# Identity matmuls in three waits of TensorE, and batch-norm statistics gathered at other tiles

## The diff under test

`PART`, the number of blocks that the early aggregation takes, becomes 64 for layer 0 and 84 for layers 1 and 2, and in layer 0 it is issued at step 72 of the loop, not at 88. Three times TensorE multiplies the identity by an identity, 256 columns wide in fp32, into a PSUM bank that nobody reads before it is overwritten: 8 times after the two weight transposes, 7 times ahead of layer 2, and 5 times ahead of the last stage's first transpose.

```diff
-    PART = 76
+    PART = (64, 84, 84)
+    WARM = (8, 7, 5)
...
             def gather_first(l):
 
-                both = stats[:, PART - 1, :].rearrange("p (a c) -> p c a", a=2)
-                dve.wait_ge(stl[l], PART)
-                link(nc.vector.bn_aggr(agg[:], stats[:, 0:PART, :].rearrange("p a c -> p (a c)")))
-                nc.vector.memset(both[:, 0, :], PART * HC / 2.0)
+                n = PART[l]
+                both = stats[:, n - 1, :].rearrange("p (a c) -> p c a", a=2)
+                dve.wait_ge(stl[l], n)
+                link(nc.vector.bn_aggr(agg[:], stats[:, 0:n, :].rearrange("p a c -> p (a c)")))
+                nc.vector.memset(both[:, 0, :], n * HC / 2.0)
...
-                if j == PART + 12:
+                if j == PART[0] + 8:
                     gather_first(0)
...
-                link(nc.vector.bn_aggr(agg[:], stats[:, PART - 1:NH, :].rearrange("p a c -> p (a c)")))
+                link(nc.vector.bn_aggr(agg[:], stats[:, PART[l] - 1:NH, :].rearrange("p a c -> p (a c)")))
...
-                halves_in_two(dve, lambda q, s: stat(l, q, q, hr[l]), PART, lambda: gather_first(l))
+                halves_in_two(dve, lambda q, s: stat(l, q, q, hr[l]), PART[l], lambda: gather_first(l))
...
+            def keep_warm(n, bank):
+
+                for _ in range(n):
+                    nc.tensor.matmul(ps[:, bank, 0:2 * P].rearrange("p (a c) -> p a c", a=2), ident[:],
+                                     ident[:].unsqueeze(1).to_broadcast([P, 2, P]), start=True, stop=True)
+
+            keep_warm(WARM[0], XBANK[1])
             pe.wait_ge(w12_ok, 1)
 
             for l, W, WS in ((1, W1T, W1S), (2, W2T, W2S)):
+                if l == 2:
+                    keep_warm(WARM[1], 6)
                 pe.wait_ge(wsc_ok, l)
...
+                if isinstance(q, int) and q == 0:
+                    keep_warm(WARM[2], 6)
                 pe.wait_ge(y_ready, q + 1)
```

More of the change, by code:

```diff
@@ L996, in gather_first @@
             def gather_first(l):
-                both = stats[:, PART - 1, :].rearrange("p (a c) -> p c a", a=2)
-                dve.wait_ge(stl[l], PART)
-                link(nc.vector.bn_aggr(agg[:], stats[:, 0:PART, :].rearrange("p a c -> p (a c)")))
-                nc.vector.memset(both[:, 0, :], PART * HC / 2.0)
+                n = PART[l]
[3 more added lines that the diff above has]
+                nc.vector.memset(both[:, 0, :], n * HC / 2.0)
                 nc.vector.tensor_copy(both[:, 1, :], agg[:, 0:1].to_broadcast([P, 2]))
-                nc.vector.tensor_scalar(both[:, 2, :], agg[:, 1:2].to_broadcast([P, 2]), PART * HC / 2.0, None,
+                nc.vector.tensor_scalar(both[:, 2, :], agg[:, 1:2].to_broadcast([P, 2]), n * HC / 2.0, None,
                                         ALU.mult).then_inc(part_ok, 1)
```

## The computation

```python
def _bn(h, gamma, beta):
    mu = jnp.mean(h, axis=0)
    var = jnp.var(h, axis=0)
    return (h - mu) * jax.lax.rsqrt(var + BN_EPS) * gamma + beta
...
sums = jax.ops.segment_sum(edge_attr, src, num_segments=n)
cnt = jax.ops.segment_sum(jnp.ones((edge_attr.shape[0],), edge_attr.dtype), src, num_segments=n)
v_e = sums / jnp.maximum(cnt, 1.0)[:, None]
out = jnp.concatenate([x, v_e, u[batch]], axis=1)
for W, b, g, bt in ((W0, b0, g0, bt0), (W1, b1, g1, bt1), (W2, b2, g2, bt2)):
    out = jax.nn.relu(out @ W.T + b)
    out = _bn(out, g, bt)
...
x = _layernorm(x + out, axis=-1)
```

## Where the time went without the edit

| what | value |
|---|---|
| median of 3 runs | 827.3 us |
| the profiled execution | 829.36 us |
| its span | 827.2 us |
| TensorE matmuls (PE) | 748.0 us, 90% |
| VectorE (DVE) | 676.8 us, 82% |
| ScalarE (ACT) | 531.7 us, 64% |
| GpSimd (POOL) | 343.8 us, 42% |
| mean granted clock of TensorE | 0.952 |

### One profiled run, no edit

The page is one execution under the profiler, slowest core; times in us unless marked ns, Lnnn a source line. Parts: engine busy times, 40 slices in busy tenths (PEclk is TensorE's granted clock), DMA queues, the critical chain, the costliest instruction groups (busy, mean ns, idle before and its releaser), DMA issues. The chain is left out here.

```text
span 827.2 us, 17239 instructions
## 1 busy us (share of the span) xinstructions
PE 748.0 (90%) x4008; PEld 523.8 (63%) x4008; DVE 676.8 (82%) x2329; ACT 531.7 (64%) x985; POOL 343.8 (42%) x679
## 2 busy tenths in 40 slices
PE   5895999999999499999998799989999899999980
PEld 3574888888888378888886444434444566666650
DVE  7764888898985079999998788886888699999992
ACT  2232555555456347777764588866778599999992
POOL 1665677767777624444443100000000154554541
PEclk9887999999999789999998899998999999999996
DMA  8999788887536477777754300000000399999972
GB/s 282 324 307 299 227 285 255 265 251 242 153 103 187 127 235 236 221 233 223 233 175 144 109 0 0 0 0 0 0 0 0 104 308 323 320 331 322 321 272 104
DMA packets 71326, 155.54 MB, mean 188 GB/s; under 512 B 10470, under 2 KB 11454, under 8 KB 71284
## 3 DMA queue, kind: packets, MB, share of 16 engines
q1 hardware_dynamic: 65012, 142.14, 54.5%
q0 software_dynamic: 6272, 12.91, 4.8%
HBM read 90.32 MB, written 64.39 MB: 187 GB/s over the span
## 5 line engine op out<-in xcount | busy, mean ns | idle before, releaser
L577 POOL DMA_INDIRECT edge_table<-rows,posI x196 | 188.9, 964 | 93.8 <-issue 63.3
L994 DVE BATCH_NORM_STATS2 stats<-h (+1 forms) x288 | 195.3, 690 | 32.3 <-ACT h L785 31.6
L1320 PE MATMUL ps<-h,oneh 128*128 (+1 forms) x384 | 170.5, 606 | 7.4 <-DVE oneh L1039 7.4
L785 ACT ACTIVATE h<-ps,bias 128x512 f32 (+1 forms) x192 | 131.9, 687 | 41.8 <-PE ps L1320 35.0
L868 DVE CUSTOM_DVE_ANT_0 junk<-ohh,ps 128x392 bf16<-128x392 bf16 x196 | 109.7, 559 | 47.1 <-PE ps L1175 46.0
L1320 PEld LDWEIGHTS ps<-h,oneh 128*128 128x128 f32 x384 | 74.3, 195 | 99.9 <-issue 95.9
L606 POOL TENSOR_TENSOR h<-h,xr 128x512 f32<-128x512 f32 x58 | 73.8, 1273 | 104.2 <-ACT xr L747 90.2
L1343 PEld LDWEIGHTS ps<-ident,stage 128*128 128x128 f32 (+1 forms) x592 | 76.7, 193 | 44.2 <-ACT stage L796 25.2
L623 POOL TENSOR_TENSOR oneh<-oneh 128x8 f32<-128x8 f32 (+1 forms) x49 | 10.2, 209 | 197.4 <-DVE oneh L1071 190.8
L1343 PE MATMUL ps<-ident,stage 128*128 128x128 f32 (+1 forms) x592 | 81.2, 281 | 2.5 <-ACT stage L796 2.4
L1335 PE MATMUL ps<-h,ident 128*128 (+2 forms) x138 | 72.9, 610 | 9.1 <-ACT h L810 6.9
(11 more groups left out here) (162 smaller groups left out, 1337.4 us busy)
## 6 DMA issues: line engine op xcount, KB each, us to landing
xr<-in_x SPq DMA_DIRECT2D x100, 256.0 KB, 5.7
h<-in_x SPq DMA_DIRECT2D x90, 256.0 KB, 4.0
out<-h SPq DMA_DIRECT2D x90, 256.0 KB, 4.3
edge_table<-zero SPq DMA_DIRECT2D x28, 790.1 KB, 11.3
tabr<-edge_table SPq DMA_DIRECT2D x65, 258.0 KB, 3.2
er<-in_edge_attr SPq DMA_DIRECT2D x24, 512.0 KB, 5.3
h<-edge_table SPq DMA_DIRECT2D x33, 258.0 KB, 3.3
edge_table<-zero SPq DMA_DIRECT2D x2, 1580.2 KB, 13.1
```

The costliest lines, as they stand in the source:

```text
L577: pool.indirect_dma_start(out=table[:, :], out_offset=bass.IndirectOffsetOnAxis(ap=posI[0:tp(t), t:t + 1], axis=0), in_=rows[0:tp(t), b % ...
L785: nc.scalar.activation(hcol(q), ps[:, s, 0:HT * pn], ACT.Relu, bias=bias[:, l:l + 1]).then_inc(hr[l], 1)
L994: nc.vector.bn_stats(dst, hcol(q)).then_inc(stl[l], 1)
L1320: nc.tensor.matmul(ps[:, s, 0:HT * pn], WS, hcol(q), start=True, stop=True).then_inc(mm[l], 1)
```

## On the chip

About level: a run takes 0.37% less time than it did.

| | before | after |
|---|---|---|
| median | 826.98 us (820.13 to 835.28, 20 runs) | 822.81 us (819.13 to 828.95, 20 runs) |
| span of the profiled execution | 827.2 us | 818.5 us |
| mean granted clock | 0.952 | 0.967 |

The ratio is 0.9963, with a 95% interval of 0.9945 to 0.9982: 3.1 us faster, between 1.5 and 4.5. It compares fast executions alone, without two slow ones of the kernel before (833.02 and 835.28 us), which is part of why it is less than the 4.2 us between the two medians of the table. Single executions of either kernel scatter over about 10 to 15 us, so one pair of traces says less about the total than about its parts. The 8.7 us between the two spans is more than the change brings.

A forecast was written before the change was run, and what follows sets the result against it. TensorE was taken to bound both layer loops. Savings of 1.3 (layer 1), 3.2 (layer 2) and 1.3 us (last stage), less 0.3 for layer 0, made 5.5 us off 827.3: 821.8 us, range 818.5 to 825.3.

The forecast's parts named there:

- The size in layer 2: Start of layer 2: half clock from 556.6 to 563.1 us, half of it lost work, so 3.2 us to be saved.
- The last stage: Half clock from 648.3 to about 652 us, VectorE waiting for the first transposes: 1.8 us at most, 1.3 taken.
- layer 1, 1.3 of 1.9 us: Start of layer 1: half clock loses 1.9 us; 1.3 counted as saved, since the clock may fall before the identities act.
- The early gathering in layer 0 only moves a stall: Layer 0: gathering statistics earlier only moves a stall of VectorE; no cost counted for it.
- The 0.3 us for 35 entries: Layer 0's closing aggregation, at about 27 ns an entry, pays 0.3 us more with 35 entries.
- Right for layers 1 and 2: Closing aggregations of 15 entries save 0.2 us each; nothing counted, as VectorE has only 14 blocks to catch up.
- The way to slower: Clock falls anyway, added matmuls overrun their waits by about 3, 3 and 2 us, VectorE falls behind: 830 us; slower 0.04.

## Looking back

### Why the prediction was right, and where it missed

The forecast was 5.5 us off, to 821.8 us, with 818.5 to 825.3 as the range. Measured were 822.81 us, and by the ratio 3.1 us off (1.5 to 4.5) in 20 runs; a second timing of 9 runs gave 5.8 us (2.9 to 8.8). The direction and the main mechanism were right. That the time came within 1.0 us of the forecast is in part luck: layer 1 gave less than its term, a gathering of statistics that was priced at nothing more than its entries seems to cost more, and the last stage and two shorter closing aggregations gave what had not been counted.

**The main cause: the granted clock at the starts of layer 2 and of the last stage.** The forecast put 3.2 and 1.3 of its 5.5 us there. With the identity multiplications alone, and every aggregation where it had been, the kernel ran 6.6 us faster than before (ratio 0.9920, 0.9889 to 0.9951); with the moved aggregations alone it stayed where it was (1.0008, 0.9979 to 1.0037). In the traces the clock at the start of layer 2 stays at 1.00, two matmuls take 1.13 and not 2.08 us, and layer 2 goes from 90.7 to 87.4 us. With the identities alone it took 87.6 us; the 0.2 us between are the shorter closing aggregation. This is right in mechanism. The timed executions bear it out: the mean granted clock was 0.960 in 49 of the kernel before and in 12 with the moved aggregations alone, 0.967 in 29 of the change and 0.969 in 6 with the identities alone.

**The size in layer 2 was that of one trace.** The forecast took half of the 6.5 us of half clock that the trace of before showed. With the moved aggregations alone the half clock lasted only 3.4 us, worth 1.7 us, behind an idle time of 3.1 and not 3.3 us. So 3.2 us is what the identities save where the half clock happens to be long, and the mean of many runs is likely to be less; how much less two traces cannot say. The trace of before was far from the usual: its mean clock of 0.952 was undercut by only one of those 49 executions. An estimate from the clock (twice what is missing to 1, times the span) gives some 79 us at half clock in that trace, and 66 us in the mean of the 49. The Trainium skill, "TensorE: Matmul & The Clock Gate", section "What's actually happening", says that the number of slow matmuls at the start of a kernel varies between runs, with 6, 11 or 14 counted for one kernel. The 6.5 and 3.4 us, here in the middle of two kernels that differ in their aggregations, agree with that.

**The last stage** was taken at 1.3 us. VectorE's idle time in front of its layer-norm statistics was 5.5 us before and 6.7 us with the moved aggregations alone, and 3.8 us in all six traces with the identities. That is 1.7 us less than before, and the smaller aggregation gave 0.2. The whole stretch went from 181.8 to 179.4 us, and three other executions with the identities had 179.8 to 179.9 us. But in two more it was 181.8 and 181.9 us. There TensorE waited 2.1 and 1.8 us for the last block of x, against 1.0 to 1.5 us, and the clock was at half for 21.0 and 18.9 us of the stage, against 13.5 to 16.6, most of it at the very end of the kernel. So the end of the stretch scatters by more than this term.

**The step that failed: "layer 1, 1.3 of 1.9 us".** The layer went from 89.4 to 89.3 us, and to 89.4 in a second trace of the change. This stretch holds layer 0's closing aggregation, which is 0.3 us longer and which the forecast had counted by itself, so the identities gave 0.3 to 0.4 us and not 1.3. The forecast named the danger, that TensorE is already sparse before the identities begin, but priced it as a loss of 0.6 us. In both traces of the change the clock fell about when the identities began, 0.2 us behind the start of the first in one and 0.6 us ahead of it in the other. They then took 5.3 and 5.0 us and not the 3.6 us of the full clock, and the layer's first matmul came 3.8 and 3.9 us after the closing aggregation began. With no identities there it came after 2.4 us, so the scaled weights waited 1.4 and 1.5 us for TensorE. The wait to be filled was shorter, too: the scaled weights were there 3.6 and 3.2 us after the first identity, so even at the full clock eight of them would have filled all of it or more. With no identities in front of layer 1 the layer took 89.7 us. With eight where the clock held it took 87.7 us (two traces, with the shorter closing aggregation), and with five where it held 88.0 (with the longer one). So beside the kernel before the term is worth about 1.7 us if the clock holds, and 0.3 to 0.4 us if it falls.

**"The early gathering in layer 0 only moves a stall" was too good.** The gathering is the early aggregation of layer 0, which the change moved from step 88 (late) to step 72 (early). The 0.3 us for 35 entries is there (1.10 against 0.78 us). But near the end of the layer VectorE comes to wait for the table's DMA, at about the time at which the late gathering kept it busy. In the five traces with the early gathering VectorE waits for the table, beyond the first wait, 3.1, 2.9, 5.5, 2.9 and 5.2 us; in the three with the late one 0, 1.0 and 0.2 us. Much of that is made up elsewhere: layer 0 took 174.9 to 175.6 us early and 173.3 to 175.1 late, in the mean 175.3 against 174.2. The clock does not explain this away: the late trace of 175.1 us (the kernel before) had some 14.6 us of the layer at half clock and the two others 7.5 and 8.6, while the trace of the change took 175.6 us with 8.4. The executions with eight identities and the late gathering (18 in two batches) have a mean of 820.0 us, those with eight and the early one (29) 822.5. The batches ran at different times and not all on one chip, so these 2.5 us are an indication: about 1.1 in layer 0, 0.3 for the entries, and the rest, if it is real, in layer 1, where with eight identities the clock fell in both traces with the early gathering and in neither with the late one. TensorE's idle time for the raw weights, just ahead of the identities, was 1.4 to 2.4 us in the five early traces and 0.9 to 1.3 in the three late ones, which could be the link. But with five identities and the early gathering the clock held behind the longest of these idle times, so the link between gathering and clock is not shown. It stays open.

**Right for layers 1 and 2:** 84 blocks save 0.22 us each at the close (0.56 against 0.78), which the forecast left out of its sum, and VectorE caught up after the later stall: its last statistics of layer 1 ended 0.6 us behind the last ReLU, as before.

**The way to slower did not come.** The forecast had feared that the clock falls all the same and the identities overrun all three waits at the half rate. That happened in front of layer 1 alone, by 1.4 and 1.5 and not 3 us, because the clock came back while they ran, in time for the first real matmul. What that gave back paid for the overrun.

### What to carry to other kernels

Filler matmuls can come too late to hold TensorE's clock: here it still fell 0.2 us after the first of them. Count the sparse time ahead of them as well, and let them end before the real operand arrives even at the half rate, or they turn into the wait that they were to fill. No run here tests that last rule at the half rate; five instead of eight left 0.9 us of room at the full clock. Price a half-clock stretch from several traces. Before a stall of one engine is moved, look at what it hid where it was: here it seems to have lain over a wait for a DMA, which was then waited for by itself.

### What the runs showed of the hardware that was not expected

Behind idle times of 3.3 and 3.1 us in front of layer 2, the half clock lasted 6.5 us in one execution and 3.4 us in another. Before layer 1 the clock fell behind idle times of 1.94 and 2.15 us and held behind one of 2.44 us. Plain multiplications of one identity by another brought the clock back: in the kernel after it went from 0.50 to 1.00 while nothing else ran on TensorE.
